# Third layer's experts: split second product with outputs turned, on one Trainium2 core

**Profile.** How to read it: one execution, slowest core, us unless ns; L and a number is a source line. 1 busy time by engine, 2 the same in 40 slices (tenths; PEclk the granted TensorE clock), 3 DMA queues, 4 the chain that set the end, 5 groups by cost and what they waited for, 6 DMA issues and landing times.

```text
span 504.9 us, 9999 instructions
## 1 busy us (share of the span) xinstructions
PE 463.7 (92%) x3765; PEld 355.1 (70%) x3765; DVE 307.8 (61%) x870; ACT 239.6 (47%) x472; POOL 143.8 (28%) x192
## 2 busy tenths in 40 slices
PE   5999999799899999997699799999999999989984
PEld 4277777536577777775398679999999764677973
DVE  3878887468966767847366743333313573876466
ACT  1758877363355755561074665555540225110630
POOL 7743325214502433213151411111300243320000
PEclk9999999999999999998799789999999999989998
DMA  8000000000000000017000001111111000000001
GB/s 301 18 2 2 1 3 1 1 2 2 0 1 3 1 1 2 2 34 300 1 1 2 21 1 43 42 43 43 42 43 43 21 1 0 1 0 2 2 0 42
DMA packets 4762, 13.53 MB, mean 27 GB/s; under 512 B 483, under 2 KB 1643, under 8 KB 4331
## 3 DMA queue, kind: packets, MB, share of 16 engines
q1 hardware_dynamic: 4714, 12.90, 7.3%
HBM read 12.37 MB, written 0.52 MB: 26 GB/s over the span
## 4 chain that ended last, share of the span: by engine, by line
PE 75%; DVE 15%; issue 4%; ACT 2%; POOL 2%; POOLq 0%; DVEq 0%
PE ps L983 68%; PE ps L1141 3%; PE ps L993 2%; DVE st L1641 1%; DVE nmx L1882 1%; PE ps L1111 1%; DVE arena L1785 1%; ACT arena L857 1%; DVE nmx L2052 1%; DVE tabs L1660 1%; DVE oK L1759 1%; POOL cT L453 1%; DVE aK L2073 1%; DVE aK L1825 1%; DVE pT L1750 1%
## 5 line engine op out<-in xcount | busy, mean ns | idle before, releaser
L983 PE MATMUL ps<-kr,qr 128*128 128x512 f32 (+3 forms) x328 | 94.5, 406 | 3.0 <-DVE nmx L1882 2.0
L983 PEld LDWEIGHTS ps<-kr,qr 128*128 128x128 f32 x328 | 63.0, 198 | 19.7 <-DVE nmx L1882 4.8
L898 ACT ACTIVATE arena<-ps,first 128x512 f32<-128x512 f32 x64 | 43.2, 686 | 40.8 <-PE ps L983 40.6
L983 PEld LDWEIGHTS ps<-fw,arena 128*128 128x128 f32 x512 | 58.3, 192 | 0.6
L983 PE MATMUL ps<-fw,arena 128*128 128x128 f32 x512 | 58.3, 275 | 0.0
L2004 DVE SCALAR_TENSOR_TENSOR aK<-ps,cw,aK 128x128 f32<-128x128 f32 x64 | 18.0, 344 | 65.0 <-PE ps L983 65.0
L844 ACT ACTIVATE pT<-ps 128x512 f32<-128x512 f32 x64 | 38.2, 598 | 35.7 <-PE ps L983 34.6
L1882 DVE TENSOR_REDUCE nmx<-ps 128x1 f32<-128x512 f32 x64 | 43.6, 685 | 18.7 <-PE ps L983 18.2
L755 ACT ACTIVATE pT<-ps,lowbias,islow 128x512 fp32r<-128x512 f32 x32 | 24.5, 781 | 22.8 <-PE ps L983 21.3
L983 PE MATMUL ps<-first 128*128 128x256 f32 (+2 forms) x132 | 34.1, 403 | 0.9 <-ACT arena L803 0.5
L1785 DVE CUSTOM_DVE_ANT_0 arena<-ps,tabs 128x320 f32<-128x320 f32 (+1 forms) x64 | 28.9, 458 | 9.5 <-PE ps L983 9.4
(11 more groups left out here) (322 smaller groups left out, 939.9 us busy)
## 6 DMA issues: line engine op xcount, KB each, us to landing
fw<-in_m_w_dram SPq DMA_DIRECT2D x2, 2048.0 KB, 10.3
fw<-in_m_w_dram SPq DMA_DIRECT2D x16, 256.0 KB, 2.9
convw<-in_convw_dram SPq DMA_DIRECT2D x1, 1600.0 KB, 10.7
rows<-in_rows_dram SPq DMA_DIRECT2D x1, 584.0 KB, 6.4
xT<-in_xT_dram SPq DMA_DIRECT2D x1, 512.0 KB, 3.7
out_dram<-aK SPq DMA_DIRECT2D x2, 256.0 KB, 2.3
w<-in_w_dram SPq DMA_DIRECT2D x1, 448.0 KB, 7.2
late<-in_late_dram SPq DMA_DIRECT2D x1, 360.0 KB, 11.2
```

Of the source, the lines that this page charges most:

```text
L898: act.activation(hid(e)[:, k, HALF * i:HALF * i + HALF], ps[:, c % 4, :], func, bias=col("L2_ffn_b1", FC * e + k)).then_inc(S(f"{pre}_h"), 1)
L983: return pe.matmul(dst, lhsT, rhs, start=start, stop=stop, skip_group_check=True)
```

**Timings so far.**

| | before |
|---|---|
| measured time, median of 3 runs | 506.86 us (506.33 to 508.21) |
| profiled execution: its time, and its span | 506.63 us, 504.9 us |
| granted TensorE clock, mean | 0.972 |
| busy: PE, DVE, ACT, POOL | 463.7, 307.8, 239.6, 143.8 us |
| chain that ended last, by engine | PE 75%, DVE 15%, issue 4%, ACT 2%, POOL 2% |
| Gelu of one cell by ACT (L898, 128x512) | 687 ns x64 |
| input of one expert by ACT (L883, 128x1024) | 1,231 ns |
| stretch 344 to 356 us: PE, DVE, ACT, POOL busy | 12.00, 3.99, 6.58, 2.17 us; granted clock 1.00 |

**Computes.**

```python
logits = xt @ Wr + br
probs = jax.nn.softmax(logits, axis=-1)
top_p, top_idx = jax.lax.top_k(probs, TOP_K)
weights = top_p / top_p.sum(axis=-1, keepdims=True)
mu = xt.mean(axis=-1, keepdims=True)
var = ((xt - mu) ** 2).mean(axis=-1, keepdims=True)
xn = (xt - mu) * jax.lax.rsqrt(var + LN_EPS)
xe = xn[None, :, :] * ln_g[:, None, :] + ln_b[:, None, :]
h = jax.nn.gelu(jnp.einsum('end,edh->enh', xe, W1) + b1[:, None, :], approximate=False)
y = jnp.einsum('enh,ehd->end', h, W2) + b2[:, None, :]
y_tok = jnp.transpose(y, (1, 0, 2))
sel = jnp.take_along_axis(y_tok, top_idx[:, :, None], axis=1)
out = (weights[:, :, None] * sel).sum(axis=1)
```

**Patch.** For experts 0 to 6 the second matrix now stands and the Gelu values move, 512 tokens at a time. Both are split into high and low parts of fp32r, three products for each pair of a feature block and a half of the tokens (`SECOND`), 24 products of 512 columns for an expert. Its output has channels on partitions and tokens along the row (turned). GpSimd rounds the second matrix (`second_high`) and the odd cells of the Gelu values; ScalarE applies Gelu a second time, with a rounded output, for the even cells; VectorE subtracts for the low parts (`second_low`, `hidden_lows`). The router's weights of an expert vary along the row now, so the turned `cw` is stored to DRAM and read back as a row repeated on all partitions (`rows_of`). VectorE multiplies outputs by that row (`scale_outputs`), GpSimd adds the results up in `out_sum`, and TensorE turns the sum back during expert 7, whose second product keeps the old form.

```diff
@@ -86,6 +86,7 @@
 
 
 PASSES = ((0, 0), (0, 1), (1, 0))
+SECOND = ((0, 0), (1, 0), (0, 1))
 
 NORMS = ["ln1", "ln2", "na", "nb", "nn", "nc", "nd"]
...
@@ -329,6 +335,24 @@
             return (c % FC, c // FC) if e == 0 else (c // 2, c % 2)
 
         xpart2 = kr[:, :, :].rearrange("p (b a) n -> p b a n", b=2)
+        w2part = tabs_parts[:, 5 * N:7 * N].rearrange("p (b a k c) -> p b a k c", b=2, a=2, k=FC)
+        hid_high = arena_r[:, 0:8 * N].rearrange("p (b k n) -> p b k n", b=2, k=FC)
+        hid_low = [v.rearrange("p (k n) -> p k n", k=FC) for v in
+                   (pT_parts[:, :], tabs_parts[:, 0:4 * N])]
+        hid_ring = (aT[:, 0:HALF], aT[:, HALF:N], arena[:, 8 * N:8 * N + HALF], arena[:, 8 * N + HALF:9 * N])
+        cw_rows = (xT, convw[:, :, :].rearrange("p k c -> p (k c)")[:, 11 * P:11 * P + N])
+        cw_dram = nc.dram_tensor("cw_rows_dram", (E, N), F32, kind="Internal").ap()
+        scaled = vaug[:, :, :].rearrange("p t c -> p (t c)")[:, 0:N]
+        out_sum = oT
+
+        def cut(v, e, c):
+
+            k, i = cell(e, c)
+            return v[:, k, HALF * i:HALF * i + HALF]
+
+        def hidden(e, c):
+
+            return cut(hid(1), e, c) if e in (0, E - 1) else hid_ring[c % 4]
         wpart2 = qr[:, :, :, :].rearrange("p b (a c) n -> p b a (c n)", a=2)
 
...
@@ -433,12 +457,24 @@
             sp.wait_ge(*at("n1_qm", T))
             sp.dma_start(fw1[:, :, :], A["m2_w1"]).then_inc(S("fw_in"), 16)
 
+            def rows_of(e):
+
+                sp.dma_start(cw_rows[e % 2][:, :], cw_dram[e:e + 1, :].partition_broadcast(P)).then_inc(S(("cw_even", "cw_odd")[e % 2]), 16)
+
+            sp.wait_ge(*at("m2_cwT", 2))
+            sp.dma_start(cw_dram, cwT).then_inc(S("cw_stored"), 16)
+            sp.wait_ge(*at("cw_stored", 16))
+            rows_of(0)
+            rows_of(1)
             for e in range(E):
                 sp.wait_ge(*at("m2_w_high", e + 1))
                 sp.wait_ge(*at("m2_w_low", e + 1))
                 sp.dma_start(fw1[:, e, :], A["m3_w1"][:, e]).then_inc(S("fv_in"), 16)
                 sp.wait_ge(*at("m2_fc2", 2 * (e + 1)))
                 sp.dma_start(fw2[:, e, :, :], A["m3_w2"][:, e]).then_inc(S("fv_in"), 16)
+                if e + 2 < E - 1:
+                    sp.wait_ge(*at("m2_scaled", 2 * (e + 1)))
+                    rows_of(e + 2)
             for i in range(2):
                 sp.wait_ge(*at(f"y_ready_{i}", 1))
...
@@ -663,7 +699,8 @@
             token_root("nb", 0)
             token_root("nn", 1)
 
-            for e in range(E):
+            def expert_input(e):
+
                 dst = (bT, cT)[e % 2]
                 if e >= 2:
                     pool.wait_ge(*at("m2_x_low", x_pieces(e - 2)))
@@ -674,8 +711,33 @@
                                        ALU.mult, ALU.add).then_inc(S("m2_xe"), 1)
                     if e == 0 and i == 0:
                         token_root("nb", 1)
+
+            def second_high(e):
+
+                if e >= 2:
+                    pool.wait_ge(*at("m2_fc2", 2 * (e - 1)))
+                copy(w2part[:, e % 2, 0, :, :], fw2[:, e, :, :]).then_inc(S("m2_w2_high"), 1)
+
+            expert_input(0)
+            expert_input(1)
+            for e in range(E):
                 if 1 <= e < E - 1:
+                    expert_input(e + 1)
                     w_high(e + 1)
+                if e < E - 1:
+                    second_high(e)
+                    for c in range(1, 2 * FC, 2):
+                        pool.wait_ge(*at("m2_hidden", 2 * FC * e + c + 1))
+                        if e == 1:
+                            pool.wait_ge(*at("m2_low", cell(e, c)[0] + FC + 1))
+                        copy(cut(hid_high[:, e % 2], e, c), hidden(e, c)).then_inc(S("m2_high_pool"), 1)
+                if e >= 2:
+                    for i in range(2):
+                        pool.wait_ge(*at("m2_scaled", 2 * (e - 1) + i + 1))
+                        if i == 0 and e >= 3:
+                            pool.wait_ge(*at("m2_summed", 2 * (e - 2)))
+                        v = halves(out_sum)[i]
+                        pool.tensor_tensor(v, v, halves(scaled)[i], ALU.add).then_inc(S("m2_summed"), 1)
 
             def count(dst, pattern, mult):
...
@@ -891,13 +953,19 @@
                     if 1 <= e < E - 1:
                         x_high(e + 1)
                     for c in range(2 * FC):
-                        act.wait_ge(*at(f"{pre}_fc1", 2 * FC * e + c + 1))
+                        n = 2 * FC * e + c
+                        act.wait_ge(*at(f"{pre}_fc1", n + 1))
                         if e >= 2 and c == 0:
                             act.wait_ge(*at(f"{pre}_fc2", 2 * (e - 1)))
-                        k, i = cell(e, c)
-                        act.activation(hid(e)[:, k, HALF * i:HALF * i + HALF], ps[:, c % 4, :], func,
-                                       bias=col("L2_ffn_b1", FC * e + k)
-                                       ).then_inc(S(f"{pre}_h"), 1)
+                        if 1 <= e < E - 1 and n >= 2 * FC + 4:
+                            act.wait_ge(*at("m2_low", n - 3))
+                        b = col("L2_ffn_b1", FC * e + cell(e, c)[0])
+                        act.activation(hidden(e, c), ps[:, c % 4, :], func, bias=b).then_inc(S("m2_hidden"), 1)
+                        if c % 2 == 0 and e < E - 1:
+                            if e == 1:
+                                act.wait_ge(*at("m2_low", cell(e, c)[0] + 1))
+                            act.activation(cut(hid_high[:, e % 2], e, c), ps[:, c % 4, :], func,
+                                           bias=b).then_inc(S("m2_high_act"), 1)
                     if e == 0:
                         for i in range(2):
...
@@ -1355,23 +1423,56 @@
                     if t % 4 == 3:
                         ins.then_inc(S(f"{pre}_lg_ps"), 1)
 
-            def experts(pre, x_ready, w_ready):
-
-                def fc2(e):
-                    w_ready(e, 1)
+            def experts(pre, x_ready):
+
+                def hidden_read(n):
+
+                    e, c = divmod(n, 2 * FC)
+                    if c % 2 or e == E - 1:
+                        pe.wait_ge(*at("m2_hidden", n + 1))
+                    else:
+                        pe.wait_ge(*at("m2_high_act", FC * e + c // 2 + 1))
+
+                def fc2_turned(e):
+
+                    pe.wait_ge(*at("m2_high_act", FC * (e + 1)))
+                    pe.wait_ge(*at("m2_high_pool", FC * (e + 1)))
+                    for k, (a, b) in enumerate(SECOND):
+                        if k < 2:
+                            pe.wait_ge(*at(("m2_w2_high", "m2_w2_low")[a], e + 1))
+                        else:
+                            pe.wait_ge(*at("m2_low", 2 * FC * (e + 1)))
+                        for i in range(2):
+                            if k == 0:
+                                if e == 1:
+                                    pe.wait_ge(*at("m2_b2", 2))
+                                elif e >= 2:
+                                    pe.wait_ge(*at("m2_scaled", 2 * (e - 2) + i + 1))
+                            src = (hid_high[:, e % 2], hid_low[e % 2])[b]
+                            for c in range(FC):
+                                ins = mm(ps[:, 4 + 2 * (e % 2) + i, :], w2part[:, e % 2, a, c, :],
+                                         src[:, c, HALF * i:HALF * i + HALF], start=k == 0 and c == 0,
+                                         stop=k == 2 and c == FC - 1)
+                            if k == 2:
+                                ins.then_inc(S("m2_fc2"), 1)
+
+                def fc2_last():
+
+                    e = E - 1
+                    pe.wait_ge(*at("m2_hidden", 2 * FC * E))
                     for t in range(T):
-                        bank = 4 + 2 * (e % 2) + t // 4
                         if t % 4 == 0:
-                            if e < 2:
-                                pe.wait_ge(*at(f"{pre}_b2", 2))
-                            else:
-                                pe.wait_ge(*at(f"{pre}_acc", T * (e - 2) + t + 4))
-                            pe.wait_ge(*at(f"{pre}_h", 2 * FC * (e + 1)))
+                            pe.wait_ge(*at("m2_scaled", 2 * (e - 2) + t // 4 + 1))
                         for c in range(FC):
-                            ins = mm(ps[:, bank, P * (t % 4):P * (t % 4) + P], hid(e)[:, c, P * t:P * t + P],
+                            ins = mm(ps[:, 6 + t // 4, P * (t % 4):P * (t % 4) + P], hid(e)[:, c, P * t:P * t + P],
                                      fw2[:, e, c, :], start=c == 0, stop=c == FC - 1)
                         if t % 4 == 3:
-                            ins.then_inc(S(f"{pre}_fc2"), 1)
+                            ins.then_inc(S("m2_fc2"), 1)
+                        if t == 3:
+                            for i in range(2):
+                                pe.wait_ge(*at("m2_summed", 2 * (e - 2) + i + 1))
```

(123 more changed lines are left out.)

**Outcome.** The kernel now needs 1.3% more time.

The kernel takes 513.53 us after the change (513.29 to 513.81, 4 runs), against 506.82 us before on the same chip: ratio 1.0128, 95% interval 1.0107 to 1.0149. It became 6.7 us slower. The profiled execution has a span of 511.6 us against 504.9.

A forecast was written before the change was run, and what follows sets the result against it. It took a VectorE-GpSimd loop of 13.5 us per expert as the bound: four rounds from 322 us end at 376, the stage closes near 391 instead of 393.3, leaving 2.3 us gain: 504.5 us, range 498 to 510.5.

The forecast's parts named there:

- TensorE's saving: In experts' second products: TensorE falls from 12.65 to about 10.7 us per expert; seven give 13.6 us, less about 1.1.
- a loop through scaling, sums, next input, low parts: Between VectorE and GpSimd, per expert: TensorE would wait in this loop, so most of the gain goes, leaving about 2.3 us.
- The length of a round: One pass of the VectorE and GpSimd helper loop per expert: 13.3 us, or 13.5 us with hand-overs.
- The start: At the second expert's scaling on VectorE: the loop's rounds start near 322 us, and four end at 376.
- The way to the other side: In the loop: TensorE idle a fifth, clock falls, GpSimd's copies stretched; round 14.5 us, time 510 us; slower given 0.25.

**Why the prediction was wrong.**

The forecast was 504.5 us (498 to 510.5); the kernel takes 513.53 us, slower by 6.7 us instead of faster by 2.3 us.

**The main cause.** The second product in its new form is cheaper on TensorE, but the helpers that it needs form a loop between VectorE and GpSimd of 14.68 us for an expert, where TensorE alone had set 12.61 us. The loop reaches TensorE through ScalarE, which stands idle 6.5 us of each round until VectorE frees a buffer for its next Gelu values. Two things make the loop that long. First, order: GpSimd adds up the last outputs ahead of making the next input, so VectorE stands idle for 3.3 us in every round. Second, stretching: each subtraction of VectorE with two inputs in SBUF and each rounding or sum of GpSimd that overlap hold each other up. With the sums moved one expert later the kernel took 504.1 us (round 13.11); with GpSimd's copies cut to one column 503.5 us (round 12.60); with both 498.8 us (round 11.50), near the 497.6 us and 10.99 us of TensorE with almost nothing beside it.

**TensorE's saving: right in sign, somewhat too large.** The forecast gave 10.7 us per expert when nothing waits. Measured with the helpers cut away: 10.99 us. The term was mis-sized by a reading: it divided TensorE's sum of durations for the eight second products (58.3 us) by eight, and durations of pipelined products overlap (64 of them are recorded with 7.31 us, and the next product starts after 7.07). By the starts in the timeline of the kernel before, an expert took 12.61 us, 7.07 us for the second product and 5.54 us for the first, where 7.3 and 5.35 us had been taken. So an expert saves 1.6 us of TensorE's time and not 1.95. The stage from the first expert's second product to the closing additions then took 79.7 us, 10.4 us less than before the change (90.1), where 13.6 less 1.1 us was forecast: seven times 1.61 us, less 0.87 us for the eight turns, give the same 10.4. In the kernel after, TensorE waited in every round, so this term did not set its time.

**That a loop through scaling, sums, next input, low parts takes most of this back: right.** It repeated in four rounds. The idle 3.3 us between the end of VectorE's scaling and its next low part are 3.1 us of the forecast (1.9 and 1.2) and hand-overs.

**The length of a round: the step that failed.** The forecast took every duration of the loop from rows in which the other engine stood idle: 0.69 and 1.22 us for subtractions, 0.62 us for a rounding. It summed to 13.5 us; 14.68 us were measured. Most of the difference lies in one place: from the start of the input's low part to the first Gelu subtraction 3.53 us went by, where 2.6 us had been summed, and the Gelu subtractions took 6.57 us in place of 6.2; the rest (4.58 us for 4.5) came as forecast. In the round that starts at 343.70 us the trace shows the three subtractions ahead of the Gelu values at 1.57, 1.09 and 1.09 us, and GpSimd's roundings beside them at 1.59, 1.05 and 1.05 us, here in the timeline of the kernel after:

```profile
343.57 0.62 POOL L540 TENSOR_SCALAR qr<-fw 128x512 fp32r<-128x512 f32 x1
343.70 1.57 DVE L2082 TENSOR_TENSOR kr<-cT,kr 128x1024 fp32r<-128x1024 f32 x1 [3.30 <-PE ps L1051]
344.16 1.59 POOL L540 TENSOR_SCALAR tabs_parts<-fw 128x512 fp32r<-128x512 f32 x1
345.19 1.09 DVE L2087 TENSOR_TENSOR qr<-fw,qr 128x512 fp32r<-128x512 f32 x1
345.72 1.05 POOL L540 TENSOR_SCALAR arena_r<-aT 128x512 fp32r<-128x512 f32 x1
346.21 1.09 DVE L2093 TENSOR_TENSOR tabs_parts<-fw,tabs_parts 128x512 fp32r<-128x512 f32 x1
346.73 1.05 POOL L540 TENSOR_SCALAR arena_r<-arena 128x512 fp32r<-128x512 f32 x1
```

The ends alternate: GpSimd 344.19, VectorE 345.27, GpSimd 345.75, VectorE 346.28, GpSimd 346.77, VectorE 347.30. After the other engine's last end each instruction ends 0.13 to 0.16 us sooner than it would take alone (0.48 and 0.49 us for roundings of 0.62, 0.53 us twice for subtractions of 0.69, 1.08 us for the input's 1.22), so all but the first 0.15 us of them goes one after the other and not side by side. The Trainium skill, "SBUF — State Buffer", section "Who interferes with whom", says this as a rule: a VectorE instruction with two SBUF inputs and a GpSimd instruction that reads SBUF share one read interface, and the second one waits for the first to end. The trace agrees, with the ends above. It also agrees with that section on the exception: the scaling, which has one input in SBUF and one in `ps`, keeps 0.68 us beside a sum. Four rounds at 1.18 us above the forecast are 4.7 us of the miss.

**The start and the rest.** The forecast had VectorE's scaling of the second expert end at 322 us; it ended at 325.7, 3.7 us later. With 4.7 us of the rounds and 1.1 us behind the stage this is 9.5 us for a miss of 9.0. Of the 3.7 us, 1.1 lie ahead of the stage. The other 2.6 lie in its first two experts, and most of them come with GpSimd's copies, as in the later rounds: with GpSimd's copies cut to one column the second expert's scaling followed the first one's after 9.11 us instead of 11.18. Not all of that is the change's. The whole kernel was 1.7 us late already at about 275 us, ahead of any changed instruction (the same addition into `aK` starts at 275.94 us before and 277.68 us after): TensorE's granted clock was 0.96 between 80 and 120 us after the change and 1.00 before it. In turn it was 0.86 between 294 and 306 us before the change and 1.00 there after it, which gave some of the delay back, and behind the stage it was 0.91 between 440 and 480 us against 0.96. The kernels with the sums moved and with the copies cut have the clock at 1.00 between 80 and 120 us, those of the other three runs have it at 0.91 to 0.96. So up to about 2.2 us of the 6.7 us lie outside the stage and go with where the clock fell; no run here tells whether the change causes that. The 4.5 us by which the stage itself grew (90.1 to 94.6 us) stand without them.

**The way to the other side.** It named copies stretched beside a busy VectorE and a falling clock, a round of 14.5 us and 510 us. The first came true, the second did not: TensorE had no products for 17% of each round (busy 12.12 of 14.68 us) and the granted clock was 1.00 in all of them. It had been treated as the unlikely case, although most terms of the loop put the two engines side by side.

**What to carry to other kernels.**

A cheaper form on the busiest engine is worth only what the slowest loop of helpers leaves, so write that loop down in program order, for every engine, and see what the next step waits behind: moving two GpSimd sums behind work that others wait for shortened the stage by 6.3 us (94.6 to 88.3). When VectorE's two-input work in SBUF and GpSimd's work overlap, add their durations: a subtraction and a rounding of 128x512 took 1.02 us as a pair here (1.31 us alone, one after the other), a subtraction and a sum 1.70 us (1.98); a row measured while the other engine was idle is no price for it. Whether anything can be handed to an engine off that pair is worth a look: the odd Gelus on ScalarE gave a round back 0.8 us although ScalarE had to make each twice.

**What the runs showed of the hardware.**

- An instruction of GpSimd on a single column costs as much as the wait for VectorE's current one: with the copies cut to one column they were recorded with 1.15 and 0.64 us, and 0.19 us where VectorE was idle. Making such work small does not make it free.
- GpSimd's sum of 128x512 takes 1.29 us with VectorE idle or reading `ps`, and 1.73 us beside two-input subtractions, which take 1.78 us beside it instead of 0.69 us: a pair starts every 1.70 us, nearly the 1.98 us of both alone.
- With TensorE busy 12.1 of 14.7 us in each round, in pieces with two gaps of 1.2 to 1.3 us, the granted clock stayed at full speed (1.00).
